# Routed experts of a gated block: gathers interleaved with the last context products, half of the turned gates made behind the first tiles

### What is the reference?

```python
def _L2_ffn_ref(x, router_w, w1, b1, w2, b2):          # layer 5
    capacity = max(1, int(Sz * CAP_FACTOR / E) + 1)     # 33
    scores = softmax(einsum('bsd,ed->bse', x, router_w), axis=-1)
    gate_vals, sel_idx = top_k(swapaxes(scores, 1, 2), capacity)
    tokens = x[b_idx, sel_idx]
    h = einsum('becd,edh->bech', tokens, w1) + b1[None, :, None, :]
    h = gelu(h, approximate=False)
    y = einsum('bech,ehd->becd', h, w2) + b2[None, :, None, :]
    gated = y * gate_vals[..., None]
    return zeros_like(x).at[b_idx, sel_idx].add(gated)

def _L3_xattn_ref(slots, P, ...):                       # layer 6, first lines
    Pn = rmsnorm(P, input_norm_w)
    k_proj = einsum('bmd,ed->bme', Pn, Wk)
    v_proj = einsum('bmd,ed->bme', Pn, Wv)
```

### What was edited?

TensorE's queue now has one context product, the first chunk's gathers, one context product, the second chunk's gathers, the last two context products, the third chunk's gathers, the turned gates of rows 0 to 3, the fourth chunk's gathers, and the turned gates of rows 4 to 7. Rows 8 to 15 are turned two at a time behind the expert tiles 1 to 4, into banks 6 and 7, and VectorE instead of ScalarE evicts them, ahead of its subtractions of expert 0. VectorE makes the gate values of the last three chunks later. ScalarE loads the Gelu table ahead of its first eviction of turned gates. The wait for all turned gates moves from the start of the expert loop to the down products. The computation is the same.

```diff
--- before.py
+++ after.py
@@ -1500,7 +1500,7 @@
         xg = big[:, 9 * D + 2 * F:XG_END].bitcast(f16).rearrange("p (r e b k) -> p r e b k", r=2, e=E, b=B)
         W16_0, LO_0 = E, FT * NCH * E
         gT = pe[0:SW, 2 * E * F:2 * E * F + B * ST * S].rearrange("p (b t s) -> p b t s", b=B, t=ST)
-        GT_BANK = (4, 6, 7)
+        GT_BANK = [(4, 6, 7)[b % 3] if b < 2 * BC else 6 + b % 2 for b in range(B)]
 
         def loaded5(e, j):
 
@@ -1603,31 +1603,36 @@
             te.wait_ge(M5["sel"], 1)
             te.transpose(bank(5)[:, 0:128], first, ident)
             te.transpose(bank(5)[:, 128:256], pick_b, ident).then_inc(M5["sel_ps"], 1)
-            pe_context(te, 3 * NCH, 4 * NCH)
             te.wait_ge(M5["ntok"], NCH)
+            pe_context(te, 3 * NCH, 3 * NCH + 1)
             pe_gather5(te, 0)
+            pe_context(te, 3 * NCH + 1, 3 * NCH + 2)
             pe_gather5(te, 1)
+            pe_context(te, 3 * NCH + 2, 4 * NCH)
+            pe_gather5(te, 2)
             te.wait_ge(X6["side"], 4 * NCH)
-            pe_gT(te, 0)
-            pe_gather5(te, 2)
-            pe_gT(te, 1)
+            for b in range(BC):
+                pe_gT(te, b)
             pe_gather5(te, 3)
+            for b in range(BC, 2 * BC):
+                pe_gT(te, b)
             te.wait_ge(M5["xg_lo"], B)
-            pe_gT(te, 2)
-            pe_gT(te, 3)
-            te.wait_ge(M5["gT"], B)
-            te.wait_ge(X6["side"], 4 * NCH)
             for e in range(E):
                 te.wait_ge(M0["w16"], W16_0 + e + 1)
                 for f in range(FT):
                     u = FT * e + f
                     if u >= 3:
                         te.wait_ge(M5["act"], u - 2)
+                    if u == 2:
+                        te.wait_ge(M5["gval"], NCH)
                     for r in range(2):
                         for n, (a, b) in enumerate(PARTS):
                             mm = te.matmul(pair(u % 3)[:, r, :], parts5(e, 0)[:, a, f * 128:(f + 1) * 128],
                                            xg[:, b, e, r * HALF:(r + 1) * HALF, :], start=(n == 0), stop=(n == 2))
                     mm.then_inc(M5["up"], 1)
+                    if 1 <= u <= BC:
+                        pe_gT(te, 2 * BC + 2 * (u - 1))
+                        pe_gT(te, 2 * BC + 2 * (u - 1) + 1)
                 if e:
                     pe_down5(te, e - 1)
             pe_down5(te, E - 1)
@@ -1659,6 +1664,7 @@
 
         def pe_down5(te, e):
             te.wait_ge(M0["lo"], LO_0 + FT * (e + 1))
+            te.wait_ge(M5["gT"], B)
             if e:
                 te.wait_ge(M5["y"], e)
             for r in range(2):
@@ -1676,19 +1682,23 @@
             act_context(act, link, 2, 3)
             act.wait_ge(M5["exp_in"], 1)
             act.activation(ex, ex, ACT.Exp).then_inc(M5["exp"], 1)
-            act_context(act, link, 3, 4 * NCH)
+            act_context(act, link, 3, 3 * NCH + 1)
             act_high(act, 0)
+            act_context(act, link, 3 * NCH + 1, 3 * NCH + 2)
             act_high(act, 1)
-            act_gT(act, 0)
+            act_context(act, link, 3 * NCH + 2, 4 * NCH)
             act_high(act, 2)
-            act_gT(act, 1)
+            act.preload_act_table_set("gelu_and_others")
+            for b in range(BC):
+                act_gT(act, b)
             act_high(act, 3)
-            act.preload_act_table_set("gelu_and_others")
-            act_gT(act, 2)
-            act_gT(act, 3)
+            for b in range(BC, 2 * BC):
+                act_gT(act, b)
             for u in range(FT * E):
                 e, f = u // FT, u % FT
                 act.wait_ge(M5["up"], u + 1)
+                if u in (0, FT):
+                    act.wait_ge(M5["gval"], 2 + 2 * e)
                 if e >= 2:
                     act.wait_ge(M5["down"], e - 1)
                 if u >= 3:
@@ -1718,11 +1728,17 @@
                 act.wait_ge(M5["xg_ps"], b + 1)
                 act.activation(xg[:, 0, :, b, :], bank(b % 4, SLOTS).rearrange("p (e k) -> p e k", e=E), ACT.Copy).then_inc(M5["xg"], 1)
 
-        def act_gT(act, c):
-            for b in range(c * BC, (c + 1) * BC):
-                act.wait_ge(M5["gT_ps"], b + 1)
-                n = 512 * GT_BANK[b % 3]
-                act.activation(gT[:, b, :, :], ps[0:SW, n:n + ST * S].rearrange("p (t s) -> p t s", t=ST), ACT.Copy).then_inc(M5["gT"], 1)
+        def turned_gates(b):
+            n = 512 * GT_BANK[b]
+            return gT[:, b, :, :], ps[0:SW, n:n + ST * S].rearrange("p (t s) -> p t s", t=ST)
+
+        def act_gT(act, b):
+            act.wait_ge(M5["gT_ps"], b + 1)
+            act.activation(*turned_gates(b), ACT.Copy).then_inc(M5["gT"], 1)
+
+        def dve_gT(dve, b):
+            dve.wait_ge(M5["gT_ps"], b + 1)
+            dve.tensor_copy(*turned_gates(b)).then_inc(M5["gT"], 1)
 
         def pe_gather5(te, c):
             te.wait_ge(M5["onehot"], c + 1)
@@ -1731,15 +1747,15 @@
                     te.wait_ge(M5["xg_lo"], b - 3)
                 te.matmul(bank(b % 4, SLOTS), ntok[:, b, :], onehot[:, b, :], start=True, stop=True).then_inc(M5["xg_ps"], 1)
 
-        def pe_gT(te, c):
-            te.wait_ge(M5["gval"], c + 1)
-            for b in range(c * BC, (c + 1) * BC):
-                if b >= 3:
-                    te.wait_ge(M5["gT"], b - 2)
-                for j in range(ST):
-                    mm = te.transpose(ps[0:SW, 512 * GT_BANK[b % 3] + j * S:512 * GT_BANK[b % 3] + (j + 1) * S],
-                                      gval[:, b, j * SW:(j + 1) * SW], ident)
-                mm.then_inc(M5["gT_ps"], 1)
+        def pe_gT(te, b):
+            te.wait_ge(M5["gval"], b // BC + 1)
+            users = [n for n in range(b) if GT_BANK[n] == GT_BANK[b]]
+            if users:
+                te.wait_ge(M5["gT"], users[-1] + 1)
+            for j in range(ST):
+                mm = te.transpose(ps[0:SW, 512 * GT_BANK[b] + j * S:512 * GT_BANK[b] + (j + 1) * S],
+                                  gval[:, b, j * SW:(j + 1) * SW], ident)
+            mm.then_inc(M5["gT_ps"], 1)
 
         def dve_onehot(dve, c):
             wide = [128, BC * E, CAP]
@@ -1799,16 +1815,22 @@
             dve.wait_ge(M5["sel_ps"], 1)
             dve_onehot(dve, 0)
             dve_onehot(dve, 1)
+            dve_low(dve, 0)
             dve_gval(dve, 0)
-            for c in range(NCH):
-                dve_low(dve, c)
-                if c + 2 < NCH:
-                    dve_onehot(dve, c + 2)
-                if c + 1 < NCH:
-                    dve_gval(dve, c + 1)
+            dve_onehot(dve, 2)
+            dve_low(dve, 1)
+            dve_onehot(dve, 3)
+            dve_low(dve, 2)
+            dve_gval(dve, 1)
+            dve_low(dve, 3)
+            dve_gval(dve, 2)
+            dve_gval(dve, 3)
             for e in range(E + 1):
                 if e < E:
                     for f in range(FT):
+                        if e == 0:
+                            dve_gT(dve, 2 * BC + 2 * f)
+                            dve_gT(dve, 2 * BC + 2 * f + 1)
                         dve.wait_ge(M5["act"], FT * e + f + 1)
                         dve.tensor_tensor(h16_5[:, e % 2, 1, f, :], h32_5[:, (FT * e + f) % 3, :], h16_5[:, e % 2, 0, f, :],
                                           SUB).then_inc(M0["lo"], 1)
```

### Where does the old version spend its time?

The page is one execution under the profiler, slowest core; times in us unless marked ns, Lnnn a source line. Parts: engine busy times, 40 slices in busy tenths (PEclk is TensorE's granted clock), DMA queues, the critical chain, the costliest instruction groups (busy, mean ns, idle before and its releaser), DMA issues.

```text
span 848.2 us, 14814 instructions
## 1 busy us (share of the span) xinstructions
PE 771.7 (91%) x5833; PEld 487.7 (57%) x5833; DVE 600.4 (71%) x1032; ACT 600.4 (71%) x1084; POOL 250.8 (30%) x228
## 2 busy tenths in 40 slices
PE   5899999998986899899988999998899969999967
PEld 3576767766533555545558856665677845544422
DVE  4986676766357888478885668886696347777877
ACT  4898888978574687634674477676887547777667
POOL 1324333334157888443000000017991012000000
PEclk9999999999996999999997999999999989999998
DMA  8300010101700101100000000051000000000001
GB/s 280 117 23 25 21 27 20 26 20 27 105 19 19 27 20 31 36 26 26 0 1 1 1 1 2 1 199 54 1 1 2 1 0 1 0 1 0 1 0 49
DMA packets 13139, 25.68 MB, mean 30 GB/s; under 512 B 3592, under 2 KB 5264, under 8 KB 12816
## 3 DMA queue, kind: packets, MB, share of 16 engines
q1 hardware_dynamic: 8976, 16.36, 6.5%
q0 software_dynamic: 4096, 8.40, 4.0%
HBM read 23.69 MB, written 1.05 MB: 29 GB/s over the span
## 4 chain that ended last, share of the span: by engine, by line
PE 73%; DVE 14%; ACT 10%; issue 2%; DMA 0%; SPq 0%; ACTq 0%; DVEq 0%
PE ps L412 10%; PE ps L379 10%; PE ps L995 6%; PE ps L1200 3%; PE ps L685 3%; PE ps L1237 3%; PE ps L1228 2%; PE ps L1667 2%; PE ps L1628 2%; PE ps L712 2%; PE ps L1218 2%; PE ps L1888 2%; PE ps L560 2%; PE ps L1887 2%; PE ps L698 2%
## 5 line engine op out<-in xcount | busy, mean ns | idle before, releaser
L1133 POOL DMA_INDIRECT pe<-in_rpe,idx x128 | 131.8, 1030 | 195.7 <-PE ps L412 112.8
L460 DVE TENSOR_TENSOR big<-l1f_w,big 128x512 f16<-128x512 f32 x128 | 87.1, 691 | 42.2 <-ACT big L446 41.1
L445 ACT ACTIVATE l1f_w<-ps,wcols 128x512 f32<-128x512 f32 x128 | 90.4, 706 | 16.1 <-PE ps L379 11.7
L379 PE MATMUL ps<-vx,big 128*128 128x512 f16 x384 | 89.9, 384 | 5.9 <-DVE vx L237 3.4
L412 PEld LDWEIGHTS ps<-big 128*128 128x128 f16 x1536 | 88.3, 98 | 8.6 <-DVE big L460 1.5
L412 PE MATMUL ps<-big 128*128 128x128 f16 x1536 | 91.0, 219 | 0.9 <-DVE big L460 0.9
L446 ACT ACTIVATE big<-ps,wcols 128x512 f16<-128x512 f32 x128 | 91.1, 712 | 0.0
L379 PEld LDWEIGHTS ps<-vx,big 128*128 128x128 f16 x384 | 37.4, 99 | 53.8 <-issue 11.6
L995 PE MATMUL ps<-nT,l1f_w 128*128 128x512 f32 x128 | 58.1, 592 | 0.0
L1566 POOL TENSOR_SCALAR big<-big,wcols 128x256 f32<-128x256 f32 x1 | 1.1, 1067 | 171.3 <-DMA big<-in_l3f_w 171.3
L872 ACT ACTIVATE big<-ps 128x1024 f32<-128x1024 f32 x32 | 32.7, 1022 | 24.7 <-PE ps L682 24.7
(11 more groups left out here) (382 smaller groups left out, 1784.0 us busy)
## 6 DMA issues: line engine op xcount, KB each, us to landing
big<-in_l0x_w SPq DMA_DIRECT2D x16, 256.0 KB, 5.5
pe<-in_l2f_w SPq DMA_DIRECT2D x16, 256.0 KB, 6.1
pe<-in_rpe,idx POOLq DMA_INDIRECT x128, 2.5
cT<-in_cT SPq DMA_DIRECT2D x1, 1024.0 KB, 8.2
l1f_w<-in_l1f_w SPq DMA_DIRECT2D x1, 1024.0 KB, 5.2
vx<-in_ctok SPq DMA_DIRECT2D x1, 1024.0 KB, 16.9
out_xT<-xT SPq DMA_DIRECT2D x4, 256.0 KB, 2.2
xT<-in_xT SPq DMA_DIRECT2D x1, 768.0 KB, 8.3
```

Of the source, the lines that this page charges most:

```text
L379: mm = te.matmul(bank(f), w16[:, e, a, f * 128:(f + 1) * 128], x16[:, c, b, :], start=(n == 0), stop=(n == 2))
L445: act.activation(h32[:, f, :], bank(f), ACT.Relu, bias=b, scale=1 / W_UP)
L460: dve.tensor_tensor(h16[:, k % 2, 1, f, :], h32[:, f, :], h16[:, k % 2, 0, f, :], SUB).then_inc(M0["lo"], 1)
L1133: pool.indirect_dma_start(out=pe[:, v * D:(v + 1) * D], out_offset=None, in_=ins["rpe"], in_offset=bass.IndirectOffsetOnAxis(ap=idx[:, v:v ...
```

### What were the times without the change?

| | before |
|---|---|
| median of 3 executions | 853.72 us (850.67 to 855.52) |
| profiled execution, its own time | 850.07 us |
| its span in the trace | 848.2 us |
| mean granted TensorE clock | 0.975 of full speed |
| TensorE matmul busy | 771.7 us (91%) |
| VectorE busy | 600.4 us (71%) |
| ScalarE busy | 600.4 us (71%) |
| GpSimd busy | 250.8 us (30%) |
| share of the chain that ended last | PE 73%, DVE 14%, ACT 10%, issue 2% |

### What was expected?

TensorE alone was taken to bound the kernel from the first down product to the last tile. 4.6 - (3.2 - 0.9) = 2.3 us gained, giving 851.3 us, range 848.0 to 854.5.

### Faster or slower?

The edit hardly moved the run time (-0.43%).

| | before | after |
|---|---|---|
| median of 11 executions | 854.23 us (850.67 to 856.76) | 850.13 us (848.68 to 853.01) |
| profiled execution, its own time | 850.07 us | 848.68 us |
| its span in the trace | 848.2 us | 846.9 us |
| TensorE matmul busy | 771.7 us | 772.3 us |
| VectorE busy | 600.4 us | 605.6 us |

The ratio after to before is 0.9957, interval 0.9943 to 0.997: 3.7 us gained, between 2.6 and 4.9. The ratio is worked out from all executions; the two medians lie 4.1 us apart, within that interval.

What follows compares the result with a forecast made beforehand.

Steps and rivals of the forecast that it cites:

- the start of the first tile: Front of layer 5: after gathers, table load and four turned sets (1.60 us), first expert tile at 604.6, 4.6 us earlier.
- The stall: Before the fourth turned set, TensorE waits for the first's bank behind the 1.28 us table load, until about 600.7.
- the size of the work behind the tiles: Experts 0 and 1: eight turned sets add 3.2 us of TensorE, 0.9 us idle absorbs part; tiles 0.86 us each.
- the stall's price at the end: Whole kernel: without TensorE's wait behind the table load, gain about 4.4 us; source of the 0.27 chance of over 0.5% faster.
- VectorE's evictions ahead of the subtractions: First four tiles each stretched over a microsecond, making a loss of about 2 us, 855.7 us; chance of slower 0.05.
- GpSimd, which the forecast ruled out: Last expert: its last piece ends at 639.83, eight microseconds before those tiles begin, so no rival; no chance of its own.

### Why the time came out close to the prediction, and which term was off

The change made the kernel faster by 0.43% (ratio 0.9957, interval 0.9943 to 0.997): 854.23 to 850.13 us. The forecast was 851.3 us, the time within half a per cent of before, and a gain of 2.3 us (taken from the 853.72 us known then, that gives 851.4, a slip of 0.1).

**Main cause.** Eight rows of turned gates, two chunks of gate values and eight of ScalarE's evictions left the stretch ahead of the first expert tile, and the gathers run between context products instead of behind them. The first tile starts 16.06 us after the turned picks instead of 20.50. Behind the tiles the eight rows cost only 0.90 us, because ScalarE paced the tiles there and TensorE had idle time: with these rows neither turned nor evicted, the first down product came at 23.86 us after the turned picks and not at 24.76. Net, the change brings the first down product 3.55 us sooner, and from it to the end 231.3 us passed against 231.2 before.

**What each part is worth.** With the interleaving of gathers and context products alone the first down product came 0.15 us later and the ratio was 1.0006 (0.999 to 1.0023). With the gates moved alone it came 1.64 us sooner and the ratio was 0.9981 (0.9964 to 0.9998). Together they gave 3.55 us: 2.1 us of it appear only when both are done (3.55 - 1.64 + 0.15). As long as all gates are turned in the front, ScalarE ends it with eight evictions, 3.18 us in one row, in both orders that were run; the table load of 1.28 us stands right ahead of them with the interleaving, and before the change it ended 0.26 us ahead of them. Once these eight are gone, TensorE's queue is the limit, and there the order counts.

**Right: the start of the first tile.** The forecast had it 4.6 us earlier, with TensorE standing still behind the Gelu table load because the fourth turned row needs the first one's bank. It came 4.44 us earlier (4.28 by its start in the chain). The stall ended 12.44 us after the turned picks where 12.0 had been forecast; shorter gathers (1.78 us for four instead of 1.87) and turned rows (1.48 instead of 1.60) made up part of that. The changed kernel's timeline shows the stall and the first tile (start us, us, engine, line, operation; L1691 is the table load, L1737 ScalarE's evictions of turned gates, L1756 TensorE's turning of them, L1630 the first expert tiles; the bracket is the idle time and what ended it):

```profile
601.38 1.28 ACT L1691 ACT_TABLE_LOAD   x1
...
602.67 1.66 ACT L1737 ACTIVATE pe<-ps 88x384 f32<-88x384 f32 x4
...
603.30 0.50 PE L1756 MATMUL ps<-consts,big 128*88 128x128 f32 x3 [1.39 <-ACT pe L1737]
...
606.92 1.51 PE L1630 MATMUL ps<-big 128*128 128x264 f16 x12
```

**Wrong: the size of the work behind the tiles.** The forecast took 0.86 us of TensorE for each of the eight tiles, 6.9 in all, so it saw 0.9 us of idle time to absorb 3.2 us of turned gates, and charged 2.3 us. The eight rows do cost TensorE what was said, 0.65 + 0.70 + 0.87 + 0.91 = 3.13 us in the chain. But the 0.86 us was the time of a tile that starts after a wait; a tile that follows other products closely takes 0.67 or 0.68 (three in 2.02). Before the change it was so too: the chain has a tile right behind a down product at 0.69 us (at 647.90), and the first four tiles together took 3.08 us, 0.77 each:

```profile
609.17 3.08 PE L1628 MATMUL ps<-big 128*128 128x264 f16 x24 [0.61 <-ACT pe L1725]
```

Eight tiles of 0.68 are 5.4 us, which with 3.13 makes the 8.54 us that the chain has from the first tiles to the first down product. The idle time to fill had been 7.81 - 5.4 = 2.4 us, not 0.9. With the eight rows left out the first down product came 0.90 us sooner than with them, so they cost 0.90 us where 2.3 had been charged. That is 1.4 us more gain than forecast; 0.2 us is lost again because the first tile came later than forecast. Together they make 3.55 us out of the forecast 2.3, and the times gave 3.7.

The Trainium skill, page "TensorE: Matmul & The Clock Gate", section "Step-by-step: what each phase is for", says that the drain of one matmul overlaps the fill of the next, so that only an isolated one pays for it. This case's trace agrees in direction: 0.86 us for six products behind a wait, 0.68 us for the same six in a stream. No run shows how much of the 0.18 us is the drain.

**Also off: the stall's price at the end.** The forecast said that without the stall behind the table load the gain would be 2.1 us larger. With the load moved to where ScalarE was idle, the first tile came 1.38 us sooner, the first down product only 0.60, and the median was 850.52 us against 850.13, which is no difference. VectorE's queue of gate values (2.33 us), evictions and subtractions then held TensorE between the first tiles, which lasted 9.48 us up to the down product instead of 8.70: the wait had changed its owner.

**Right: the rivals that did not come.** VectorE's evictions ahead of the subtractions, which the forecast had as its way to a loss of 2 us, did not turn the gain into a loss; they cost part of the 0.90 us at most. GpSimd, which the forecast ruled out because it was done eight microseconds ahead of the last expert's tiles, did not hold them either, but most of that room went. In the changed kernel its last piece ends at 643.99 us, and the tiles of the last expert begin at 646.46:

```profile
641.38 2.61 POOL L1581 TENSOR_TENSOR pe<-pe 128x512 f16<-128x512 f32 x2
```

That is 2.5 us where there had been 8.1 (639.83 and 647.90). Of the 5.6 us lost, 3.55 are the tiles' earlier time; the other 2.0 is GpSimd itself, which took 53.1 us from the turned picks to this point instead of 51.2.

The 2.5 us are no reserve to count on. With the table load moved, the first down product came only 0.60 us sooner, but GpSimd took 55.0 us (648.40 - 593.37) and the room was gone. These are its last piece in that kernel, the first tile of the last expert in the chain, and that tile's wait (engine, line, released by: us in total, times, longest us):

```profile
645.33 3.07 POOL L1581 TENSOR_TENSOR pe<-pe 128x512 f16<-128x512 f32 x2
...
648.53 0.79 PE ps L1630 x6
...
PEld ps L1630 <- POOL pe L1581: 0.2, 1, 0.2
```

The piece ended 0.13 us ahead of the tile, and TensorE's weight load waited 0.2 us for it. Why GpSimd took longer there was not examined.

**What stays open.** No run tells how the 0.90 us behind the tiles divides between TensorE's 3.13 us and VectorE's evictions of 0.5 us each; the changed kernel's chain is TensorE alone there (5.41 + 3.13 us), which speaks for the former. No run kept the order of the gate values while moving only the turned rows, so those two are priced together.

### What carries over to other kernels?

Work moved behind a loop whose pace another engine sets costs only what exceeds the idle time there, and this idle time must be counted with the duration that an instruction group has in a stream, not behind a wait: 0.68 against 0.86 us here nearly tripled the room. Two reorderings of one front are not to be summed: look for what ends the front after the first one, as an engine's tail of evictions can hide all that an earlier start upstream gives. After each step ask which engine's queue is next, here VectorE's and then GpSimd's.

### What did the runs show of the hardware?

The table load took 1.28 us in every trace, and in the changed kernel the next eviction began within 0.02 us of its end (601.38 + 1.28 = 602.66, next start 602.67). The Trainium skill, page "ScalarE: Activation LUTs", section "What ACT_TABLE_LOAD costs", gives about 1283 ns for the load, which agrees, and a drain of about 1380 ns besides for every switch to a different set; here no such time stands on either side of it (the high part ahead of it ends at 601.36), so the measurement decides: 1.28 us. The same page's section "Table sets: the hidden batching unit" says that copy is in every set. The traces agree: ScalarE evicts turned gates by copy behind the Gelu table's load, and no second load (1.28 us) stands between these evictions or ahead of the first Gelu.

Identical code ahead of layer 5 took 588.7 to 593.4 us up to the turned picks in the six traces, more than the whole gain. The granted clock does not account for all of it. This is the stretch up to 585 us of the kernel before and after (stretch, its us, busy us and count of PE, PEld, DVE, ACT and POOL, mean granted clock with 1 for 2.4 GHz, so that a mean below 1 holds some time at 1.2 GHz, DMA share, GB/s):

```profile
0.00:585.00 585.00, 544.61 (x4705) 348.88 (x4705) 415.71 (x745) 411.59 (x778) 189.37 (x177) 0.98 0.15 42
```

```profile
0.00:585.00 585.00, 544.46 (x4700) 348.53 (x4701) 416.46 (x735) 410.50 (x776) 188.45 (x175) 0.98 0.15 42
```

The first is of before, the second of after. Both have 0.98, and still the turned picks lie 2.2 us apart. Of the other four traces, the one at 0.98 reached the picks at 591.75 us and the three at 0.97 at 592.51, 593.18 and 593.37, so a lower clock goes with a later start, but what set the differences was not examined. Two single spans would have put this change at 1.3 us; distances inside one trace and repeated times both put it near 3.6.
